# Norms between two attentions moved into linear attention's units, and softmax attention's first V chunks in own banks

## The diff under test

The loop over four rounds goes. Each batch's norms become steps of four tiles that stand in fixed units after the batch's own first unit: statistics in unit 9, root in 10, first pass in 11, second pass in 12, squares in 13, scale in 21, transposes in 22 and the output bias in 23. They work in place in `ao_all`, the transposes use bank 4, and the squares' unused results go to `slab_x`. What would fall behind unit 63 (all steps of the last batch, and scale, transposes and bias of the one before) stays behind the units. The low part of the V weights moves from GpSimd to VectorE. The first four V chunks of softmax attention go to banks 2, 5, 6 and 7, and VectorE rotates Q and K after the first of them is copied.

```diff
+        N_STATS, N_ROOT, N_FIRST, N_SECOND, N_SQUARE, N_SCALE, N_TURN, N_BIAS = 9, 10, 11, 12, 13, 21, 22, 23
+        def norm_at(n, first):
+            b, r = divmod(n - first, HALF * TB)
+            return b if r == 0 and 0 <= b < NB and n < AUNITS else None
...
# GpSimd
+            def output_bias(b):
+                pool.wait_ge(xnT_done, b + 1)
+                ab = ao_all[:, b * TB:(b + 1) * TB, :]
+                nc.gpsimd.tensor_tensor(ab, ab, rows[:, R_OB:R_OB + D].unsqueeze(1).to_broadcast([P, TB, D]), ALU.add).then_inc(ao_set, 1)
...
+                if norm_at(n, N_BIAS) is not None:
+                    output_bias(norm_at(n, N_BIAS))
             pool.wait_ge(w_split, 2)
-            nc.gpsimd.tensor_tensor(w_hl[:, 1].bitcast(F32R), w_src, w_hl[:, 0], ALU.subtract).then_inc(w_split, 1)
-            with pool.Fori(0, NB // 2) as g:
...
+            nc.gpsimd.tensor_tensor(w_hl[:, 1, :, 0:2].bitcast(F32R), w_src[:, :, 0:2], w_hl[:, 0, :, 0:2], ALU.subtract)
+            for b in norm_left(N_BIAS):
+                output_bias(b)
...
# ScalarE
+            def deviation(b):
+                act.wait_ge(a3_var, b + 1)
+                if b:
+                    act.wait_ge(h2_ready, b)
+                nc.scalar.activation(std[:, 0:TB], mv[:, 0:TB, 1], ACT.Sqrt, bias=eps_col).then_inc(a3_std, 1)
+            def norm_squares(b):
+                act.wait_ge(h2_ready, b + 1)
...
+                for t in range(TB):
+                    at = b % 2 * TB + t
+                    m = nc.scalar.activation(slab_x[:, (b * TB + t) * P:(b * TB + t + 1) * P], ao_all[:, b * TB + t, :], ACT.Square,
+                                             accum_out=ms[:, at:at + 1])
+                m.then_inc(a3_ms, 1)
+            def rms_root(b):
+                act.wait_ge(a3_ms, b + 1)
+                m = ms[:, b % 2 * TB:(b % 2 + 1) * TB]
+                nc.scalar.activation(m, m, ACT.Sqrt, bias=eps_col, scale=1.0 / D).then_inc(a3_rms, 1)
+            def save_xn(b, turned):
+                act.wait_ge(xnT_done, b + 1)
+                nc.scalar.activation(slab_x[:, b * SEQ:(b + 1) * SEQ], turned[:], ACT.Copy).then_inc(xnT_saved, 1)
...
                     save_kT(n + 1)
+                if norm_at(n, N_TURN) is not None:
+                    save_xn(norm_at(n, N_TURN), bank[4])
...
+                if norm_at(n, N_ROOT) is not None:
+                    deviation(norm_at(n, N_ROOT))
+                    if norm_at(n, N_ROOT):
+                        rms_root(norm_at(n, N_ROOT) - 1)
+                if norm_at(n, N_SQUARE) is not None:
+                    norm_squares(norm_at(n, N_SQUARE))
...
+            deviation(NB - 1)
+            rms_root(NB - 2)
+            norm_squares(NB - 1)
+            rms_root(NB - 1)
+            save_xn(NB - 2, bank[0])
+            save_xn(NB - 1, bank[1])
...
# TensorE
+            def turn_xn(b, to):
+                pe.wait_ge(xn_ready, b + 1)
+                for t in range(TB):
+                    m = nc.tensor.transpose(to[:, t * P:(t + 1) * P], ao_all[:, b * TB + t, :], ident)
+                m.then_inc(xnT_done, 1)
...
# TensorE, in new_state(n)
                 pe.wait_ge(kT_ready, states(min(n + 1, AUNITS - 1)))
+                if norm_at(n, N_TURN) is not None:
+                    pe.wait_ge(xnT_saved, norm_at(n, N_TURN) + 1)
...
                     turn_k(n + 1)
+                if norm_at(n, N_TURN) is not None:
+                    pe.wait_ge(kT_ready, states(n))
+                    pe.wait_ge(st_ready, states(n - 1))
+                    turn_xn(norm_at(n, N_TURN), bank[4])
                 values(n)
...
# TensorE, project_v(c) in softmax attention
-                if c:
+                to = bank[(2, 5, 6, 7)[c] if c < TB else 2]
+                if c >= TB:
                     pe.wait_ge(v_ready, c)
...
-                    m = mm(bank[2][:], x_hl[:, b % 2, xp, t * P:(t + 1) * P].bitcast(F32R),
+                    m = mm(to[:], x_hl[:, b % 2, xp, t * P:(t + 1) * P].bitcast(F32R),
...
# VectorE
+            def statistics(b):
+                dve.wait_ge(x1_done, b + 1)
...
+            def norm_first(b):
+                dve.wait_ge(a3_std, b + 1)
+                link(v.reciprocal(std[:, 0:TB], std[:, 0:TB]), a3_dve, next(in_norm))
+                for t in range(TB):
+                    m = v.scalar_tensor_tensor(ao_all[:, b * TB + t, :], x_all[:, b * TB + t, :], mv[:, t, 0:1], mod_all[:, b, 4, :],
+                                               ALU.subtract, ALU.mult)
+                link(m, a3_dve, next(in_norm))
+            def norm_second(b):
...
+            def norm_scale(b):
+                dve.wait_ge(a3_rms, b + 1)
...
                     residual(turned_in(n))
+                for first, work_on in ((N_STATS, statistics), (N_FIRST, norm_first), (N_SECOND, norm_second), (N_SCALE, norm_scale)):
+                    if norm_at(n, first) is not None:
+                        work_on(norm_at(n, first))
             residual(NB - 1)
...
-            with dve.Fori(0, NB // 2) as g:
...
+            statistics(NB - 1)
+            norm_first(NB - 1)
+            norm_second(NB - 1)
+            norm_scale(NB - 2)
+            dve.wait_ge(w_split, 2)
+            v.tensor_tensor(w_hl[:, 1, :, 2].bitcast(F32R), w_src[:, :, 2], w_hl[:, 0, :, 2], ALU.subtract)
+            norm_scale(NB - 1)
             phase_end(dve, a_done)
...
-            for c in range(TB):
-                save_v(c)
+            save_v(0)
             for which in range(2):
                 rotate(which, 0)
+            for c in range(1, TB):
+                save_v(c)
             for which in range(2):
                 high_part(which, 0)
```

More of the change, by code:

```diff
@@ L327, in build_block, with norm_left @@
                                      "ao_set"))
-        a3_inv, qk_link, sq_ready, bias_link = (
-            sem("a3_inv"), sem("a1_qk_link"), sem("a1_sq_ready"), sem("a1_bias_link"))
-        A3D = 4
+        qk_link, sq_ready, bias_link = (sem("a1_qk_link"), sem("a1_sq_ready"), sem("a1_bias_link"))
+        N_STATS, N_ROOT, N_FIRST, N_SECOND, N_SQUARE, N_SCALE, N_TURN, N_BIAS = 9, 10, 11, 12, 13, 21, 22, 23
+        def norm_at(n, first):
+            b, r = divmod(n - first, HALF * TB)
+            return b if r == 0 and 0 <= b < NB and n < AUNITS else None
+        def norm_left(first):
+            return [b for b in range(NB) if b * HALF * TB + first >= AUNITS]
+        h2_ready = sem("a3_h2_ready")
         q_saved, k_saved, q_swapped, k_swapped, inv_done, inv_saved, rb_in = (
@@ L542, in _ @@
                     set_v((b + 1) * TB + t)
-            pool.wait_ge(ld_wqkv, 16)
+                if norm_at(n, N_BIAS) is not None:
+                    output_bias(norm_at(n, N_BIAS))
             pool.wait_ge(w_split, 2)
-            nc.gpsimd.tensor_tensor(w_hl[:, 1].bitcast(F32R), w_src, w_hl[:, 0], ALU.subtract).then_inc(w_split, 1)
-            with pool.Fori(0, NB // 2) as g:
[L547 to L550, removed]
+            nc.gpsimd.tensor_tensor(w_hl[:, 1, :, 0:2].bitcast(F32R), w_src[:, :, 0:2], w_hl[:, 0, :, 0:2], ALU.subtract)
+            for b in norm_left(N_BIAS):
+                output_bias(b)
             phase_end(pool, a_done)
@@ L683, in _ @@
             save_qk(NB - 1)
+            def deviation(b):
[5 more added lines that the diff above has]
+                act.wait_ge(h2_ready, b + 1)
+                if b == 0:
+                    act.wait_ge(x_clear, 80)
+                if b >= 2:
+                    act.wait_ge(xn_ready, b - 1)
+                for t in range(TB):
[10 more added lines that the diff above has]
+                nc.scalar.activation(slab_x[:, b * SEQ:(b + 1) * SEQ], turned[:], ACT.Copy).then_inc(xnT_saved, 1)
             def feature_exp(f, c):
@@ L732, in _ @@
             save_att(NB - 1)
-            def deviation(g):
-                act.wait_ge(a3_var, g + 1)
-                nc.scalar.activation(std[:, 0:TT], mv[:, 0:TT, 1], ACT.Sqrt, bias=eps_col).then_inc(a3_std, 1)
             act.wait_ge(x1_done, NB)
@@ L1081, in _ @@
             project(NB - 1)
[L1082 to L1089, removed]
+            turn_xn(NB - 2, bank[0])
+            turn_xn(NB - 1, bank[1])
             def project_qk(n, u):
@@ L1145, in turn @@
                     pe.wait_ge(pT_ready, 4 * u + t)
+                else:
+                    pe.wait_ge(v_ready, TB)
                 for h in range(2):
@@ L1514, in divide @@
                                 ALU.mult).then_inc(att_ready, 1)
+            in_norm = count_from(1)
+            def statistics(b):
+                dve.wait_ge(x1_done, b + 1)
+                for t in range(TB):
+                    m = v.bn_stats(stats[:, t, :], x_all[:, b * TB + t, :])
+                m.then_inc(a3_dve, 1)
+                wait_apart(dve, a3_dve, next(in_norm))
+                for t in range(TB):
+                    m = v.bn_aggr(mv[:, t, :], stats[:, t, :])
+                m.then_inc(a3_var, 1)
+            def norm_first(b):
```

(21 more changed lines are left out.)

## The computation

```python
x = x + ga * attn(h, Wqkv, bqkv, Wout, bout, omega, quad_nodes, quad_weights)   # linear attention
h = layernorm(x) * (1 + cb) + sb
xn = h / sqrt(mean(h * h) + eps) * gamma1
q = rope(xn @ q_w + q_b); k = rope(xn @ k_w + k_b); v = xn @ v_w + v_b
attn_out = softmax_causal(q @ k.T / 8) @ v @ o_w + o_b + xn
...
```

## Where the time went without the edit

| | us |
|---|---|
| median of 3 runs (lowest to highest) | 1506.64 (1506.61 to 1515.66) |
| the profiled execution, its own time | 1516.84 |
| its span in the profile | 1515.0 |
| PE busy in the span | 1202.4 (79%) |
| DVE busy | 1085.1 (72%) |
| POOL busy | 909.2 (60%) |
| ACT busy | 847.1 (56%) |

### Profiler output for the unedited kernel

How to read it: one execution, slowest core, us unless ns; L and a number is a source line. 1 busy time by engine, 2 the same in 40 slices (tenths; PEclk the granted TensorE clock), 3 DMA queues, 4 the chain that set the end, 5 groups by cost and what they waited for, 6 DMA issues and landing times.

```text
span 1515.0 us, 31443 instructions
## 1 busy us (share of the span) xinstructions
PE 1202.4 (79%) x10362; PEld 840.4 (55%) x10362; DVE 1085.1 (72%) x2994; ACT 847.1 (56%) x2096; POOL 909.2 (60%) x718
## 2 busy tenths in 40 slices
PE   4884989999851499999999999999999973387750
PEld 2443656666641356666666666666666652276640
DVE  7654767777758478887988888898898865144335
ACT  3444444444423278887787877778787772133210
POOL 0225867788721255655577586766758545477773
PEclk7676989999985589999999999999999995599885
DMA  9999960000100122322223223322323211487747
GB/s 327 409 409 408 368 85 2 2 2 2 44 2 0 28 69 73 80 75 72 71 78 84 76 82 80 83 71 80 90 64 94 76 47 42 130 234 210 198 124 228
DMA packets 143912, 178.12 MB, mean 118 GB/s; under 512 B 23568, under 2 KB 106032, under 8 KB 143632
## 3 DMA queue, kind: packets, MB, share of 16 engines
q1 hardware_dynamic: 127728, 153.37, 33.3%
q0 software_dynamic: 7104, 14.66, 2.7%
q10 hardware_dynamic: 8928, 8.16, 1.8%
HBM read 58.98 MB, written 87.78 MB: 97 GB/s over the span
## 4 chain that ended last, share of the span: by engine, by line
PE 43%; DVE 19%; POOL 14%; issue 14%; ACT 6%; DMA 3%; SPq 1%; DVEq 0%; ACTq 0%; POOLq 0%
PE bank L909 30%; POOL y_rows L625 7%; PE pt_banks L1149 5%; PE pt_banks L909 3%; PE bank L978 2%; DVE slab_q L1583 1%; PE bank L1035 1%; POOL x_rows L615 1%; DVE q_hl L1574 1%; POOL k_hl L568 1%; DVE slab_q L1569 1%; POOL x_rows L582 1%; DVE sq_qkn L1488 1%; DVE work L1476 1%; ACT spare L702 1%
## 5 line engine op out<-in xcount | busy, mean ns | idle before, releaser
L562 POOL TENSOR_TENSOR slab_k<-slab_q 128x512 f32<-128x512 f32 x128 | 211.2, 1669 | 203.0 <-DVE slab_q L1569 202.9
L1583 DVE CUSTOM_DVE_ANT_0 slab_q<-bank,const 128x128 f32<-128x128 f32 (+2 forms) x384 | 181.4, 509 | 86.6 <-PE bank L909 84.2
L772 ACT ACTIVATE slab_v<-pt_banks 128x256 f32<-128x256 f32 (+3 forms) x256 | 179.9, 703 | 109.8 <-PE pt_banks L1149 105.6
L767 ACT ACTIVATE slab_q<-slab_q,low 128x128 f32<-128x128 f32 (+2 forms) x384 | 219.1, 574 | 10.4 <-DVE low L1583 10.0
L1569 DVE TENSOR_TENSOR slab_q<-slab_k,rope 128x1024 f32<-128x1024 f32 x128 | 160.7, 1257 | 1.1 <-DMA slab_k<-slab_k 1.1
L909 PE MATMUL bank<-slab_v,mod_store 128*64 128x512 f32 (+3 forms) x1024 | 152.0, 438 | 10.0 <-issue 10.0
L909 PE MATMUL bank<-k_hl,q_hl 64*128 64x256 f32 (+2 forms) x1152 | 153.3, 371 | 7.4 <-POOL k_hl L568 6.2
L1149 PE MATMUL pt_banks<-const,slab_q 128*128 128x128 f32 x1024 | 152.2, 282 | 4.6 <-ACT slab_v L772 4.6
L526 POOL TENSOR_SCALAR work<-work,small 128x512 f32<-128x512 f32 x64 | 127.6, 1994 | 46.0 <-ACT work L689 42.6
L625 POOL DMA_INDIRECT y_rows<-slab_v,slab_q x126 | 122.0, 968 | 52.4 <-issue 38.1
L1149 PEld LDWEIGHTS pt_banks<-const,slab_q 128*128 128x128 f32 x1024 | 110.8, 141 | 43.5 <-issue 23.9
(11 more groups left out here) (292 smaller groups left out, 2698.4 us busy)
## 6 DMA issues: line engine op xcount, KB each, us to landing
x_rows<-slab_x SPq DMA_DIRECT2D x5, 13000.0 KB, 80.4
slab_k<-slab_k SPq DMA_DIRECT2D x512, 64.0 KB, 2.1
mod_store<-inv_rows SPq DMA_DIRECT2D x128, 128.0 KB
w_in<-w_rows SPq DMA_DIRECT2D x64, 128.5 KB
slab_q<-x_rows SPq DMA_DIRECT2D x126, 65.0 KB
w_in<-w_rows ACTq DMA_DIRECT2D x62, 128.5 KB
w_rows<-in_w SPq DMA_DIRECT2D x2, 2048.0 KB, 56.4
picks<-y_rows SPq DMA_DIRECT2D x4, 768.0 KB, 4.7
```

The costliest lines, as they stand in the source:

```text
L562: nc.gpsimd.tensor_tensor((q_rot, k_rot)[which][:, u % 2, :], part[:, 2 * which, :], part[:, 2 * which + 1, :], ALU.add).then_inc((q_ready ...
L767: nc.scalar.activation(pr, pr, ACT.Exp, bias=low[:, t, h:h + 1], scale=-1.0, accum_out=rsum[:, u % 2, t, h:h + 1]).then_inc(p_exp, 1)
L772: nc.scalar.activation(pt[:, :, 0:t + 1, t * P:(t + 1) * P], pt_banks[:, :, 0:(t + 1) * P].rearrange("p h (k q) -> p h k q", q=P), ACT.Cop ...
L1583: v.tensor_tensor_reduce(out=prob[t][:, h, :], in0=bank[3 + h][:, score_cols(t)], in1=mask_b[:, SEQ - n:SEQ], scale=1.0, scalar=3e38, op0= ...
```

## Expected

TensorE was taken to lead in linear attention (27.1 of 30 us busy), VectorE between the attentions (49.9 of 61). Removing 51 us with 26 us showing again nets 25 us: 1482 us, range 1464 to 1500.

## Measured

Faster: a run takes 0.7% less time than it did.

Over 20 runs of each, the median went from 1511.53 to 1503.32 us: the ratio is 0.993, with a 95% interval from 0.9911 to 0.9949. That is 8 us, a third of the 25 us forecast, and outside the range; it falls within the 1% either way that was given a chance of 0.20. The profiled execution after has a span of 1503.2 us, the one before 1515.0.

A forecast was written before the change was run, and what follows sets the result against it.

The forecast's parts named there:

- 25 us forecast: Whole kernel: net gain of 25 us, from 51 us removed and 26 us showing again, giving 1482 us.
- What was taken off the path: Gap between the attentions and opening of softmax attention: 51 us removed, 45 in the gap and about 6 in the opening.
- the opening: Start of softmax attention: with own banks and rotation after the first V chunk, the first rotation starts about 6 us earlier.
- the 16 us: Norms left behind the units: estimated at 16 us where 61 stood, 45 us saved.
- the first pass of the last batch: Behind the last residual, normalise step on VectorE: 2 us, from the rows for eight tiles, halved.
- no table had to be loaded: Behind the units, the forecast counted a table load of 1.28 us on top of VectorE's work.
- 0.5 us a tile for first passes: Norm steps inside the units: VectorE's first passes run at about 0.5 us a tile while GpSimd works.
- What was added to VectorE: Units of linear attention: some 6 us of VectorE norm work came in per batch.
- How much of it shows: Units of linear attention: with VectorE idle 6.3 us in 30, 4 us a batch shows, 26 over six and a half batches.
- The way to no gain: Units: late VectorE and table loads stretch each batch by 8 us, 52 in all, giving about 1507 us.

## Looking back

### Why the prediction was wrong

The main cause: the norm steps inside the units of linear attention delayed a VectorE clip; ScalarE's exponential waited for that clip at the head of its queue; and the copies that TensorE needs stood behind the exponential (at the roots, behind two table loads too). TensorE waited, and its granted clock fell. The units took back 37.0 of the 49.4 us that were gained elsewhere. Moving the copies ahead of the exponentials, with no work taken away, brought the changed kernel from 1503.3 to 1472.3 us (the kernel before had medians of 1511.5 and 1515.0 us beside the two) and its batches from 43.2 to 38.0 us. The same reordering of the kernel before moved a batch by 0.4 us only.

- **What was taken off the path: right.** 51 us were forecast. Behind the units 61.0 us became 16.8 (forecast 16), and the opening went from 22.3 to 17.1 us (5.2, forecast 6). The opening alone, on the kernel before, took the whole to 1508.8 us, against 1515.2 for the kernel before beside it. Two errors inside the 16 us cancelled in part, which was luck: the first pass of the last batch took 5.07 us beside GpSimd's subtraction (forecast 2), and no table had to be loaded, because the last root in the units had left the right one in place. The forecast's 0.5 us a tile for first passes was a mean over eight tiles (3.97 us) of which the first alone took 2.13 us and the others some 0.27; the same profile also holds a first tile of 4.86 us, beside the 6.81 us of GpSimd's subtraction, which the estimate passed over.
- **What was added to VectorE: near.** Some 6 us a batch were forecast. Busy time rose from 142.5 to 168.6 us in five batches, 5.2 us each. The first pass took 1.14 us in a unit and not 2.
- **How much of it shows: the step that failed.** From VectorE's 6.3 idle us in 30 it was estimated that 4 us a batch would show, 26 us in all. It was 6.7 us in each whole batch, more than VectorE's whole added work of 5.2. Idle time in an engine that takes turns with three others is not slack at the place where a step is put: there the next instruction of the same engine was already what another engine's queue stood still for. With the order changed the same VectorE work costs a batch 1.5 us against the kernel before and 1.9 us against that kernel in the same order.
- **Units without clips confirm it.** In the last batch, from its third unit on, no clips are left to make, and the steps of statistics, first and second pass lengthen their units by 0.04 us at most (3.37 and 3.37, 3.38 and 3.37, 3.76 and 3.80). The roots' unit is 0.2 us longer (4.00 and 4.20).
- **The granted clock was not in the sum.** In each of the five whole batches it fell for part of a unit to the lower of its two levels (1.2 in place of 2.4 GHz; a mean of 0.68 to 0.73 over the unit), each time behind a wait of TensorE of 1.5 to 1.9 us, and in one batch once more behind a wait of 1.0 us; sixteen products took 2.08 us there instead of 1.16. Over five batches the mean was 0.95, and TensorE's instructions took some 10 us longer (177.8 us, against 167.7 for the same ones at 1.00): that much of the 33.5 us by which the five batches grew. With the roots replaced by a plain scaling, which loads no table, it was 0.99 and a batch 1.8 us shorter (1493.7 us in all); with the copies ahead it was 1.00.
- **The way to no gain was named, with its causes, and given too little weight.** It said that a late VectorE and the table loads could stretch a batch by 8 us. They stretched it by 6.7, together with the clock. Doing only a quarter of the norm work on VectorE shortened a batch by 2.5 us, doing away with the loads by 1.8, which leaves 2.4 of the 6.7 to neither alone; both at once were not tried. The link that was missed is ScalarE's order.
- **What stays open.** After the reordering 1.9 us a batch remain. By the units' lengths they lie at the roots (1.0 us) and where TensorE turns the normed tiles behind VectorE's scale (1.6 us), less 0.7 us in the unit after. In the last batch, where no exponentials are left, the unit of that turn is 1.6 us longer too, in either order (4.82 against 3.18), and TensorE waits 1.0 us in it for the scale: so this part is not ScalarE's order. Moving the scale one unit ahead was tried only in the old order, where it made the whole batches longer (44.1 us), but cut that last unit to 4.30 and left the one ahead of it at 3.80.

### What to carry to other kernels

Before work is put into an engine's idle time, ask which instruction of that engine comes next and who waits for it at the head of a queue: the added time passes through to every instruction behind that wait. In an engine's order, what feeds the bounding engine stands ahead of what waits for a busy one. And read a change by stages: here two gains that were forecast within 1 us each were largely hidden under one loss, in a stage where TensorE's work hardly changed.

### What the runs showed of the hardware

- In the changed kernel a change of ScalarE's table cost just its load: an exponential ended at 288.10, the load ran from 288.12 for 1.28 us and the root started at 289.42. The Trainium skill (ScalarE: Activation LUTs, "What ACT_TABLE_LOAD costs") gives 1283 ns for the load, which agrees, and a drain of about 1380 ns with it, which does not show here.
- A pass of VectorE over two tensors was held up by one GpSimd operation and not by another. Of the four tiles of the first pass behind the units, the first took 4.28 us and ended 0.1 us after GpSimd's subtraction into the weights' low part; the other three took 0.8 us together. In a unit the first pass of four tiles took 1.14 us while GpSimd's clip ran:

```profile
486.73 4.49 POOL L562 TENSOR_TENSOR w_hl<-slab_v,w_hl 128x2048 fp32r<-128x2048 f32 x1 [12.70 <-ACT w_hl L784]
...
487.08 4.28 DVE L1576 SCALAR_TENSOR_TENSOR ao_all<-x_all,mv,mod_store 128x128 f32<-128x128 f32 x1
...
293.58 1.49 POOL L544 TENSOR_SCALAR kf<-kf 128x512 f32<-128x512 f32 x1
...
294.01 1.14 DVE L1576 SCALAR_TENSOR_TENSOR ao_all<-x_all,mv,mod_store 128x128 f32<-128x128 f32 x4
```

  Beside GpSimd's add of the output bias (1.26 us from 495.84) the first tile of VectorE's scale took 1.40 us, and again ended 0.1 to 0.2 us after it. GpSimd's operation reads two tensors in these two cases and one in the clip; whether that makes the difference was not tried.
- TensorE's granted clock fell behind some short waits and not behind others. The profile before holds one wait of 2.1 us in TensorE that no engine explains (up to 214.08), and the three units from the one that holds it took 20 us instead of 14, at granted clocks of 0.97, 0.50 and 0.74. In the changed kernel with VectorE's scale put one unit earlier, a single wait of 2.42 us was followed by a unit at 0.73, and another of 2.49 us by one at 1.00. Six of the eight profiles of this study hold a wait like the first, of 2.0 to 3.75 us and ending between 206 and 215 us, whatever the kernel; in the other two the longest is 1.0 and 1.1 us. What it waits for was not tried; it is one reason why the early units differ by some us between profiles.
